# Graph attention and GIN: x in column halves, weights on their own semaphore, score rows by one transpose, x2 behind the first adjacency chunk

### What is the reference?

```python
# x: (4096, 128), adj: (4096, 4096) of 0/1, f32
def gat(h, adj, W, a):                      # 4 heads of 32
    hp = (h @ W).reshape(n, H, FH)
    s = jnp.einsum('nhf,hf->hn', hp, a_src)
    d = jnp.einsum('nhf,hf->hn', hp, a_dst)
    e = leaky_relu(s[:, :, None] + d[:, None, :], 0.2)
    e = jnp.where(adj[None] > 0, e, -jnp.inf)
    out = jnp.einsum('hij,jhf->ihf', softmax(e, axis=2), hp)
    return elu(out.reshape(n, H * FH))

def conv(x, adj, eps, W, b):
    ax = adj @ x
    h = ax + (1.0 + eps[0]) * ax
    for i in range(3):
        h = relu(h @ W[i].T + b[i])
    return h

x = layernorm(x + gat(x, adj, W, a))
m = concatenate((conv(x, adj, eps1, W1, b1), conv(x2, adj, eps2, W2, b2)), axis=1)
x = layernorm(x + m @ Wm.T + bm)
```

### What was edited?

- x comes in two column halves on two semaphores; TensorE turns the first half and makes block 0's score rows from it while the second loads, and GpSimd issues chunk 0's adjacency behind the first half.
- The six layer weights and Wm are loaded right behind x on a semaphore of their own, and are copied to `wt` by ScalarE after the exponentials.
- The score rows of all blocks, once eight matmuls and two 4-partition copies, are one 128x128 transpose of the score columns, copied by VectorE and stored by SP's queue.
- x2 is loaded when the products of x and chunk 0's adjacency are there, into the place of xT; its maximum, parts and remainder are spread over chunks 1 to 3 of block 0. TensorE leaves x2 out of chunks 0 to 2 of block 0 and adds it at the block's end.
- VectorE turns chunk 0's tiles between other work, and makes 4 of the 16 compares of block 0's first chunk.
- GpSimd issues adjacency chunks 1 and 2 behind the x2 remainder.

```diff
+ACT_OPEN = 12
-X2_FROM = 0
+X2_FROM = 3
...
-        x2raw = flat_ring[:, RING * H * CH - NT * F:].rearrange("p (t f) -> p t f", f=F)
+        x2raw = xT.rearrange("p (t f) -> p t f", f=F)
...
 # SP
-            for b in (0, 2, 1, 3):
-                sp.dma_start(xs[b * Q:(b + 1) * Q, :, :]..., x_v[b]).then_inc(x_landed, 16)
+            for half in range(2):
+                for b in (0, 2, 1, 3):
+                    sp.dma_start(xs[b * Q:(b + 1) * Q, half * NT // 2:(half + 1) * NT // 2, :]...,
+                        x_v[b, :, half * NC // 2:(half + 1) * NC // 2]).then_inc(x_landed[half], 16)
+            for l in range(L):
+                sp.dma_start(wraw[:, l, :], w1[l]).then_inc(wt_landed, 16)
+                sp.dma_start(wraw[:, L + l, :], w2[l]).then_inc(wt_landed, 16)
+            sp.dma_start(wraw[:, 2 * L:2 * L + 2, :], ...).then_inc(wt_landed, 16)
...
+            sp.wait_ge(xw_sums, NC)
+            sp.wait_ge(adj_landed[K - 1], 16 * NB)
             for b in (0, 2, 1, 3):
                 sp.dma_start(x2raw[b * Q:(b + 1) * Q, :, :]..., x2_v[b]).then_inc(x2_landed, 16)
-            for l in range(L): ...          # the weights, on gin_w_landed
+            sp.wait_ge(s_row_ready, 1)
+            sp.dma_start(s_v, s_rows[:]).then_inc(s_stored, 16)
...
# GpSimd
-            pool.wait_ge(x_landed, 16 * NB)
+            pool.wait_ge(x_landed[0], 16 * NB)
             load_chunk(0)
...
-            pool.wait_ge(s_row_sums, 2)
+            pool.wait_ge(x2_second, 1)
             load_chunk(1)
             load_chunk(2)
...
# TensorE
-            pe.wait_ge(x_landed, 16 * NB)
-            for g in range(NC): ...         # transposes of x
+            pe.wait_ge(x_landed[0], 16 * NB)
+            turn_x(range(NC // 2))
+            pe.wait_ge(w_src_ready, 1)
+            pe.wait_ge(xt_even, 1)
+            for h in range(H):
+                last = pe.matmul(ps[:, 4 + h, :], w_src_all[:, h, :], xT[:, 0:CH], start=True, stop=True)
+            last.then_inc(s_first_sums, 1)
+            pe.wait_ge(x_landed[1], 16 * NB)
+            turn_x(range(NC // 2, NC))
...
-            pe.wait_ge(gin_w_landed, 16 * (2 * L + 6))
+            pe.wait_ge(wt_landed, 16 * (2 * L + 1))
...
+            pe.wait_ge(ds_ready, NC)
+            pe.transpose(ps[:, 4, 0:P], s_cols[:], ident[:]).then_inc(s_turned, 1)
-            for half in range(2):
-                for g in range(half * 4, half * 4 + 4):
-                    last = pe.matmul(ps[0:H, g, :], wext[:, F + H:F + 2 * H], xT[:, g * CH:(g + 1) * CH], ...)
-                last.then_inc(s_row_sums, 1)
...
# ScalarE, compare_first
                 (four compares, four exponentials)
+                act.wait_ge(wt_turned, 1)
+                act.activation(wt[:]..., ps[:, 6:8, :]..., ACT.Copy).then_inc(wt_ready, 1)
-                for k, h in steps[4:10]:
+                for k, h in steps[4:6]:
                     greater(0, 0, 0, k, h)
-                for half in range(2): ...   # s_rows copied from PSUM, first_parts(half)
+                for j in range(2):
+                    first_parts(j)
-                act.dma_start(s_dram, s_rows).then_inc(s_stored, 16)
-                for k, h in steps[10:]:
+                for k, h in steps[6:ACT_OPEN]:
                     last = greater(0, 0, 0, k, h)
                 last.then_inc(act_steps, 1)
                 for c in range(1, NC):
                     if c == 1:
+                        for j in (2, 3):
+                            first_parts(j)
+                    if c == 2:
                         act.wait_ge(x2_scale, 1)
-                        act.wait_ge(s_stored, 16)
                         act.activation(x2part[:, 0], x2raw, ACT.Copy, scale=x2top[:, 2:3]).then_inc(x2_first, 1)
-                    if c == 2:
-                        act.wait_ge(x2_second, 1)
-                    if 2 <= c < 5: ...
+                    if 3 <= c < 5: ...       # first_parts(2c-2), first_parts(2c-1)
...
# VectorE
+            turn(0, 0, 0)
+            dve.wait_ge(s_turned, 1)
+            dve.tensor_copy(s_rows[:], ps[:, 4, 0:P]).then_inc(s_row_ready, 1)
             dve.wait_ge(topall_ready, 1)
...
+            turn(0, 0, 1)
             dve.wait_ge(vz_ready, 2)
...
             def open_stage():
-                for j in range(2): product(j)
-                for t in range(K): turn(0, 0, t)
-                for j in range(2): second_parts(j)
-                for j in range(2, 4): product(j)
+                product(0); product(1); turn(0, 0, 2)
+                second_parts(0); second_parts(1); turn(0, 0, 3)
+                product(2); product(3)
 
             def feed_first_chunk(c):
-                if c == 1: ...              # the x2 remainder
+                if c == 1:
+                    x2_maximum()            # waits for x2_landed
+                    second_parts(2); second_parts(3)
+                    x2_scales()
+                if c == 2:
+                    product(4); product(5)
+                if c == 3:
+                    x2_rest()
+                if 3 <= c < 5: ...          # second_parts(2c-2), second_parts(2c-1)
+                if c == 3: ...              # product(6), product(7)
```

More of the change, by code:

```diff
@@ L74, in gat_gin_resnorm_kernel @@
         KEPT = 2
-        s_dram = nc.dram_tensor("s_rows", [H, N], F32).ap()
+        s_dram = nc.dram_tensor("s_rows", [NC, H, K, P], F32).ap()
         mask_dram = nc.dram_tensor("mask_words", [NC - KEPT, P, NC * CH], I32).ap()
@@ L88, in gat_gin_resnorm_kernel @@
         wext = sb("wext", [P, F + 2 * H], F32)
-        ds = sb("ds", [P, NT, 2 * H], F32)
+        d_cols = sb("d_cols", [P, NT, H], F32)
+        s_cols = sb("s_cols", [P, NT * H], F32)
+        s_rows = sb("s_turned_rows", [P, P], F32)
         dneg = sb("dneg", [P, NT, H], F32)
@@ L113, in gat_gin_resnorm_kernel @@
         ps = ctx.enter_context(nc.psum_tensor("ps", [P, 8, 512], F32))
-        flat_ring = ring[:].rearrange("p r h i -> p (r h i)").bitcast(F32)
         group_parts = parts[:, :, :, 0:2 * H * G].rearrange("p t r (q n) -> p t r q n", q=2)
@@ L123, in gat_gin_resnorm_kernel @@
         late = 2 * GROUP * (2 * H * G + F)
-        s_rows = flat_parts[0:H, late:late + N]
-        wraw = flat_parts[:, late + N:late + N + (2 * L + 2) * P].rearrange("p (l n) -> p l n", n=P)
-        x2raw = flat_ring[:, RING * H * CH - NT * F:].rearrange("p (t f) -> p t f", f=F)
+        wraw = flat_parts[:, late:late + (2 * L + 2) * P].rearrange("p (l n) -> p l n", n=P)
+        x2raw = xT.rearrange("p (t f) -> p t f", f=F)
         xw = maskT[:, 1].bitcast(F32).rearrange("p c i -> p (c i)").rearrange(
@@ L164, in gat_gin_resnorm_kernel @@
         mask_v = [maskT[:, r].rearrange("p c i -> p (c i)") for r in range(2)]
-        s_v = s_dram.rearrange("h (c i) -> c h i", i=CH)
-        x_landed = sem("x_landed")
+        s_v = s_dram.rearrange("c h k i -> (c h k) i")
+        x_landed = [sem(f"x_landed{half}") for half in range(2)]
         w_landed = sem("w_landed")
+        wt_landed = sem("wt_landed")
         gin_w_landed = sem("gin_w_landed")
@@ L196, in gat_gin_resnorm_kernel @@
         wt_ready = sem("wt_ready")
-        s_row_sums = sem("s_row_sums")
+        s_turned = sem("s_turned")
         s_row_ready = sem("s_row_ready")
@@ L317, in attention_output, with hp_bank @@
                                      rden[:, t0:t1].unsqueeze(3).to_broadcast([P, t1 - t0, H, FH]), ALU.mult)
+        def hp_bank(g):
+            return 2 * ((g + 2) % 4)
         steps = [(k, h) for k in range(K) for h in range(H)]
@@ L326, in act_count @@
                 return ACT_STEPS
-            return len(steps) if c == 0 else ACT_FIRST
+            return ACT_OPEN if c == 0 else ACT_FIRST
         pool_tiles, dve_tiles = (0,), tuple(range(1, K))
@@ L341, in _ @@
             sp.dma_start(a_all, a.partition_broadcast(P)).then_inc(w_landed, 16)
-            for b in (0, 2, 1, 3):
-                sp.dma_start(xs[b * Q:(b + 1) * Q, :, :].rearrange("p (c k) f -> p c (k f)", k=K),
-                             x_v[b]).then_inc(x_landed, 16)
+            for half in range(2):
+                for b in (0, 2, 1, 3):
+                    sp.dma_start(xs[b * Q:(b + 1) * Q, half * NT // 2:(half + 1) * NT // 2, :].rearrange(
+                        "p (c k) f -> p c (k f)", k=K),
+                        x_v[b, :, half * NC // 2:(half + 1) * NC // 2]).then_inc(x_landed[half], 16)
+            for l in range(L):
+                sp.dma_start(wraw[:, l, :], w1[l]).then_inc(wt_landed, 16)
+                sp.dma_start(wraw[:, L + l, :], w2[l]).then_inc(wt_landed, 16)
+            sp.dma_start(wraw[:, 2 * L:2 * L + 2, :],
+                         wm.rearrange("o (q i) -> o q i", q=2)).then_inc(wt_landed, 16)
             def load_s(n, par):
-                sp.dma_start(s_all[:, par, :, :], s_v[n].partition_broadcast(P)).then_inc(s_landed[par], 16)
```

(169 more changed lines are left out.)

20 lines of the change are left out of this document (6 added, 14 removed).

### What did one profiled run look like?

How to read it: one execution, slowest core, us unless ns; L and a number is a source line. 1 busy time by engine, 2 the same in 40 slices (tenths; PEclk the granted TensorE clock), 3 DMA queues, 4 the chain that set the end, 5 groups by cost and what they waited for, 6 DMA issues and landing times.

```text
span 747.5 us, 16765 instructions
## 1 busy us (share of the span) xinstructions
PE 681.4 (91%) x7040; PEld 552.2 (74%) x7040; DVE 525.4 (70%) x866; ACT 527.9 (71%) x745; POOL 221.9 (30%) x237
## 2 busy tenths in 40 slices
PE   1740899899999999999999999999999999999985
PEld 1610799899899999999999999999984444545542
DVE  1539996999999899899899989989877011111112
ACT  1439999999999998999898999899632233232213
POOL 1309023316535254652851440522412000000000
PEclk9966899999999999999999999999999999999998
DMA  8949999602961960990690200010015103333001
GB/s 199 141 40 96 212 106 180 104 2 109 117 73 54 173 73 15 190 95 2 182 110 7 58 16 2 2 30 2 2 38 216 30 14 141 141 140 135 10 11 28
DMA packets 35549, 61.65 MB, mean 82 GB/s; under 512 B 4500, under 2 KB 26260, under 8 KB 33940
## 3 DMA queue, kind: packets, MB, share of 16 engines
q0 software_dynamic: 18432, 16.79, 24.8%
q1 hardware_dynamic: 17040, 43.79, 19.6%
q10 hardware_dynamic: 8, 0.07, 0.0%
HBM read 94.11 MB, written 16.84 MB: 148 GB/s over the span
## 4 chain that ended last, share of the span: by engine, by line
PE 71%; ACT 18%; SPq 4%; DMA 3%; issue 2%; DVE 1%; DVEq 0%; ACTq 0%
PE ps L578 25%; PE ps L588 23%; ACT ring L688 16%; PE ps L627 15%; PE ps L609 6%; DMA eps_all<-in_L_gnn_eps_dram 2%; PE ps L617 2%; ACT parts L695 1%; DMA s_rows<-parts 1%; SPq L377 1%; SPq L378 1%; SPq L372 1%; SPq L379 1%; SPq L369 0%; ACT parts L715 0%
## 5 line engine op out<-in xcount | busy, mean ns | idle before, releaser
L688 ACT ACTIVATE ring<-s_all,dbig 128x512 fp8e4<-128x512 f32 x590 | 432.0, 860 | 24.4 <-PE ps L578 24.4
L578 PE MATMUL ps<-parts,ring 128*128 128x132 f16 x4096 | 415.3, 222 | 23.3 <-DVE parts L926 20.1
L588 PE MATMUL ps<-parts,maskT 128*128 128x260 f16 x2048 | 393.2, 273 | 0.2 <-issue 0.2
L578 PEld LDWEIGHTS ps<-parts,ring 128*128 128x128 fp8e4 x4096 | 324.6, 97 | 52.1 <-issue 24.7
L985 DVE TENSOR_SCALAR ring<-s_all,dneg 128x512 uint8<-128x512 f32 x434 | 226.1, 613 | 18.6 <-PE ps L578 18.6
L588 PEld LDWEIGHTS ps<-parts,maskT 128*128 128x128 fp8e4 x2048 | 161.4, 97 | 0.4 <-issue 0.4
L964 DVE TENSOR_TENSOR ring<-ring,maskT 128x2048 int32<-128x2048 int32 x64 | 151.3, 2365 | 6.6 <-ACT ring L688 6.6
L1094 DVE TENSOR_TENSOR sums<-ps,xs 128x512 f32<-128x512 f32 x8 | 5.5, 692 | 134.7 <-PE ps L617 134.7
L448 POOL DMA_DIRECT2D mask<-in_adj_dram x128 | 76.6, 620 | 72.8 <-DVE maskT L865 41.5
L627 PE MATMUL ps<-maskT,mask 128*128 128x512 fp8e4 x384 | 89.6, 387 | 0.0
L805 ACT ACTIVATE s_all<-ps,bias 128x512 f32<-128x512 f32 x48 | 33.0, 687 | 62.4 <-PE ps L609 62.4
(11 more groups left out here) (109 smaller groups left out, 349.9 us busy)
## 6 DMA issues: line engine op xcount, KB each, us to landing
mask<-in_adj_dram POOLq DMA_DIRECT2D x128, 128.0 KB, 17.3
mask_words<-maskT SPq DMA_DIRECT2D x6, 2048.0 KB, 7.8
maskT<-mask_words SPq DMA_DIRECT2D x4, 2048.0 KB, 9.1
s_all<-s_rows SPq DMA_DIRECT2D x7, 1024.0 KB, 15.3
ring<-mask_words SPq DMA_DIRECT2D x2, 2048.0 KB, 11.2
xs<-in_x_dram SPq DMA_DIRECT2D x4, 512.0 KB, 8.7
ring<-in_L_gnn_x_dram SPq DMA_DIRECT2D x4, 512.0 KB, 15.0
x_sums<-sums SPq DMA_DIRECT2D x8, 256.0 KB, 10.8
```

The costliest lines, as they stand in the source:

```text
L578: mm = pe.matmul(ps[:, bank, at:at + HB], ringf8[:, c % RING, h, cols, k], head_parts[:, c * K + k, h], start=(c == 0 and k == 0 and (h == ...
L588: mm = pe.matmul(ps[:, 2 * t + 1, HB:HB + width], maskTf8[:, par, c, cols, k], z_x2_part[:, c * K + k, r, 0:width], start=False, stop=done ...
L688: return act.activation(ringf8[:, c % RING, h, :, k], s_all[:, par, h, :], ACT.Relu, bias=dbig[:, c * K + k, h:h + 1], scale=STEP_GAIN, sa ...
```

### What were the times without the change?

| what | value |
|---|---|
| median of the timed runs | 750.4 us |
| the profiled execution | 749.65 us, span 747.5 us |
| PE busy | 681.4 us (91%) |
| DVE busy, ACT busy | 525.4 us (70%), 527.9 us (71%) |
| chain that ended last, by engine | PE 71%, ACT 18%, SP's queue 4%, DMA 3% |
| one ScalarE compare (L688) | 860 ns mean, ten in 7.3 us back to back |
| one VectorE compare (L985) | 613 ns mean, six in 2.5 us back to back |
| one mask (L964) | 2365 ns mean |
| one turn of a tile (L865) | 1220 ns mean |
| x2 maximum L859, first part L728, remainder L926 | 4.4, 3.7, 4.5 us |
| GpSimd issues adjacency chunk 0 / chunks 1 and 2 from | 15.7 us / 57.5 us |

### What was expected?

The prediction took the opening to bound the kernel, with TensorE nearly full afterwards. Block 0 ending 10 us earlier and 2 us less starvation behind it gave 750.4 - 12 = 738.5 us, range 730 to 746.

### Faster or slower?

Faster: a run takes 1.2% less time than it did.

The changed kernel took 740.96 us (median of 4 runs, 740.3 to 742.92), the kernel before on the same chip 750.47 us (4 runs): 9.5 us less between the medians. The ratio, taken from the means of the runs, is 0.9882, 95% interval 0.9849 to 0.9916. Forecast were 738.5 us in a range of 730 to 746. The profiled execution has a span of 739.3 us against 747.5.

A forecast was written before the change was run, and what follows sets the result against it.

The forecast's parts named there:

- three waits: Opening: ScalarE's wait for the small loads, TensorE's for the x2 remainder and the wait for whole x all go.
- ScalarE's compares at 29 us: Opening of block 0: with x in halves, ScalarE starts comparing from 29 instead of 50.2 us.
- the start of attention at 51 to 54 us: Block 0: TensorE starts near 51 to 54 in place of 77.3 us, 25 us earlier.
- chunk 3's mask near 86 us: Block 0, where x2 enters: x2 maximum, first part and remainder (4.4, 3.7, 4.5 us) delay this mask to near 86.
- most of the 25 us gained at the start would be given back: Block 0: x2 preparation between chunks 1 and 4 on VectorE and ScalarE leaves 10 us by block end, near 128.
- the new bound of TensorE's start: Opening: chunk 0's adjacency, issued 6 us earlier and without x2 beside it, lands near 39 to 42 us.
- Five chunks of 7.4 us: Block 0 after chunk 3's mask: TensorE needs these plus about 5 us of postponed x2 matmuls, ending near 128.
- Another 2 us: Behind 130 us: ScalarE and VectorE are ahead by then, so the starved stretch shrinks by another 2 us.
- The rival that did not come: Block 0: adjacency for chunks 1 and 2 over 25 us late stalls the masks, 755 us; slower given 0.06.

### Why was the prediction right, and what it had too large?

**Main cause.** The kernel before held its opening behind one semaphore: eight weight transposes waited for all small loads together, the last of which (eps, 0.5 KB) landed at 47.2 us. It was issued only at 31.8 us, because SyncE's queue spent 16.1 us on issuing the loads of the biases and the first eps (15.7 to 31.8 us), and it took 15.4 us to land. The weights themselves, the last of them issued at 15.2 us, had landed 18.0 us later, at about 33. In the kernel before with nothing changed but a separate semaphore for the seven weight loads, the transposes ran at 35.6 us, attention started at 64.5 instead of 77.3 us, and the time was 739.57 us: 11.4 us less than the 751.01 us of the kernel before on the same chip, with a ratio of 0.9854 (0.9799 to 0.9908). The whole change reached 0.9882 (0.9849 to 0.9916). Its other parts together add nothing that can be measured. The forecast counted three waits as taken out together (the small loads, x2, and x as a whole); taking out the first alone was enough.

**What the forecast had right.** It put ScalarE's compares at 29 us (29.4), the start of attention at 51 to 54 us (50.9), chunk 3's mask near 86 us (85.1), and said that most of the 25 us gained at the start would be given back, because the x2 maximum, first part and remainder now sit between chunks on VectorE and ScalarE. The runs bear this out. With the x2 maximum left out (4.42 us of VectorE) the changed kernel took 736.03 us, 4.9 us less; with x2 needed by the first chunk again it took 748.98 us, 8.0 us more; with x waited for whole, 745.71 us, 4.7 us more, while chunk 3 started 4.5 us later. Each time the end followed chunk 3 or the end of block 0. The start of attention did not set it: without the maximum it moved by 0.8 us and the time by 4.9.

**What it had wrong on the way.** It called block 0's adjacency the new bound of TensorE's start, landing at 39 to 42 us. It had landed by 36.2 us, and VectorE turned its last tile at 40.7 without having waited (0.35 us is the longest idle time in front of any of the four turns): the bound was VectorE's own queue (column sums, turns, products, compares, the first mask). The start it gave, 51 to 54 us, came out nearly right all the same, and in that there is some luck.

**What was too large.** The forecast gain was 12 us, 10 up to the end of block 0 and 2 behind it; the measured one is 9.5, in the two profiled executions 9.0 and -0.8. (The 10 were counted from 138.0 us, where VectorE began to copy block 0's sums out; TensorE ended the block at 138.9.) Two terms of the sum are off:

- Five chunks of 7.4 us were counted from chunk 3's mask, all at full pace. TensorE had stood still for 7.9 us before them, and its granted clock was at the lower of its two levels, 1.2 GHz, for the first 5 us. The windows of the changed kernel (PE, PEld, DVE, ACT, POOL busy; granted clock, DMA share, GB/s) show it:

```profile
77.30:85.10 7.80, 0.00 (x0) 0.00 (x0) 7.80 (x13) 6.42 (x9) 7.80 (x12) 0.64 1.05 85
85.10:90.00 4.90, 4.83 (x36) 4.17 (x37) 4.90 (x7) 4.90 (x8) 4.90 (x10) 0.52 1.12 104
90.00:100.00 10.00, 10.00 (x133) 9.44 (x131) 10.00 (x13) 10.00 (x15) 10.00 (x19) 1.00 1.12 106
```

  36 matmuls in 4.9 us, then 133 in 10: by this count the slow stretch cost about 2.2 us (36 matmuls at the later pace take 2.7). From 85.17 to the end of block 0 at 129.87 are 44.7 us, against 37 + 5.4 for the chunks and the postponed matmuls; the difference is 2.3. The kernel before paid the same once, at 77.3 us; the changed kernel pays it for chunks 0, 1 and 3, and the one at chunk 3 lies on the path. The Trainium skill ("TensorE: Matmul & The Clock Gate", "What's actually happening") says that the array's clock is gated to half, 1.2 GHz, while the engine has been idle and is released by activity. The rows agree: 0.52, then 1.00.

- Another 2 us were expected after block 0, because ScalarE and VectorE would be ahead of TensorE. They were, and it brought nothing. The kernel before lost 2.40 us at the start of block 1, where TensorE waited for ScalarE to copy block 0's sums out. In the changed kernel that wait is gone, but the copies now end with the block, at 130.5 us, and with them GpSimd's additions on these sums begin, at 130.6. VectorE still has the compares of block 1's third chunk and then the mask of its second chunk in its queue. Beside GpSimd's work the seven compares took 6.40 us instead of the usual 2.89 and the mask 3.15 instead of 2.27, and TensorE waited 2.70 us for it, up to 139.98. In the kernel before and in the one with the separate semaphore alone the same slow compares (7.22 us at 144.85, 7.26 at 132.65) come one chunk later, behind that mask, and nobody waited for them. With the usual durations the mask would have been ready near 135.5 (an estimate from these rows), before TensorE needed it at 137.3. That the copies are spread over 9.5 us by the 24 postponed x2 matmuls of each tile is not the cause: with x2 needed by the first chunk again no matmuls are postponed, and the same rows stand there, 6.39, 3.15 and a wait of 2.69 us. No run took GpSimd's work away, so that it is what lengthens the compares is read from these traces and not shown by a change. On top of it TensorE's clock fell again after the wait:

```profile
139.90:144.60 4.70, 4.62 (x40) 4.06 (x41) 4.70 (x8) 4.70 (x7) 0.94 (x1) 0.64 1.12 109
```

  The kernel before kept 1.00 after its 2.40 us (48 matmuls in the 3.70 us from 141.30 on); with the separate semaphore alone the clock fell too, behind a wait of 2.72 us (33 matmuls in the 4.10 us from 129.10 on, granted 0.58). The 40 matmuls of the row above would have taken about 3.0 us at the full pace, so this cost another 1.6. The changed kernel thus lost about 4.3 us at this point where the kernel before lost 2.4; 1.0 us came back later (between 160 and 585 us TensorE was busy for 425.0 us instead of 424.0).

**Why the other parts net out.** They buy an attention start at 50.9 instead of 64.5 us and spend it. Loading x2 behind block 0's adjacency moves its 4.4 us maximum from 34.8 us, where VectorE would have waited for ScalarE until 41.0 anyway, to 50.4 us, where VectorE has no idle time; GpSimd's reduction over the partitions follows it on the path. The x2 matmuls are left out of chunks 0 to 2, where TensorE has gaps, and come back as 4 x 1.34 = 5.4 us (1.34 us each in the chain of waits) at the end of block 0, where it has none. So chunk 3's mask, at 85.1 us, is 2.8 us ahead of the kernel with the separate semaphore alone (87.9), and block 0 ends 3.4 us behind it (129.9 against 126.5). How much of this belongs to each of the smaller parts (the score rows by one transpose, four compares on VectorE) was not run, and neither was the changed kernel with x2 loaded early, nor the x halves added to the separate semaphore alone.

**The rival that did not come.** The forecast named late adjacency as the way to 755 us, since the adjacency of blocks 1 and 2 is issued at 76.0 instead of 57.5 us. Its first tile was turned at 87.3 us without idle time in front of it, 11.3 us after its issue, and the other three turns during block 0 have no idle time in front of them either.

### What carries over to other kernels?

A wait on a semaphore that counts many loads waits for the last of them: give the loads that a critical instruction needs a count of their own before anything is moved. An earlier start of the bound engine is worth only what is left at the first point where the feeding engine's queue is full; follow that queue (here VectorE up to chunk 3's mask). That preparations belong where that queue idles follows from this; no run here put x2's back there. Work that is postponed into a stretch where the bound engine is full is paid in full there (here 5.4 us), and pays only if what it makes way for gains more: with the rest of the change in place it did, by 8.0 us.

### What did the runs show of the hardware that was not expected?

- A 0.5 KB load issued at 31.8 us in the kernel before landed at 47.2 us, 15.4 us later, as GpSimd's adjacency loads were ending; in that stretch (25 to 50 us) the 16 DMA engines were 92% busy. In the changed kernel the eps loads, issued from 40.5 us on behind that adjacency, landed 7.8 us after their issue. The Trainium skill ("DMA: Bandwidth & Descriptors", "Issuing engines are not separate DMA queues") says that DMAs of SyncE and GpSimd run on the same 16 engines and interleave. The trace fits.
- Seven VectorE compares took 6.40 us at 130.4 us in the changed kernel, 7.26 us at 132.7 us with the separate semaphore alone and 7.22 us at 144.9 us in the kernel before, where they usually take 2.9. All three stretches fall together with GpSimd's tensor operations on the sums of block 0 (from 130.63 us in the changed kernel, 130.27 and 142.40 in the others). No run isolated this. The Trainium skill ("SBUF — State Buffer", "Who interferes with whom") says that GpSimd and a VectorE operation in a two-port mode, which `tensor_scalar` can be in where its operands allow it, lock each other out of a shared pair of ports. The trace fits, but doesn't show the mode.
- GpSimd's reduction over the partitions took 0.40 us at 29.8 us of the changed kernel, and 2.46 us at 54.95, on the path, where it ran beside two of VectorE's `tensor_tensor` operations (54.76 to 57.18 us). VectorE's next instruction was released by its end at 57.4. Without the x2 maximum the same reduction took 1.28 us, again beside such operations. Spans on GpSimd are rough, and no run isolated this either.
